# Decay exponents and the mask beyond the diagonal blocks by one 32-row product, the diagonal blocks' mask by four small products

## The edit

One product now gives all the differences of four heads: its left operand is the 32 rows of cT that belong to the chunk, its right operand the same 32 rows of a new array er. In er the first 24 rows hold minus one at their own head, three rows hold the cumulative sums themselves (put there by small DMA transfers from cT, with rows of ones against them in cT), and three rows hold -1e30 for the column blocks of 32 that are wholly masked for a row block. The triangle inside each diagonal block of 32 x 32 comes from four products of 32 rows, 32 stationary columns and 4 x 32 moving columns. GpSimd fills er in a new step, fill_er. The order of steps changes on all engines.

The diff, with ORDER cut to the whole lists of TensorE and GpSimd and the beginning of VectorE's:

```diff
     "tensor": """
-        turn_xn keep_warm turn_xn project_half project_x project_half project_x project_half project_x
-        keep_warm project_half project_x turn_xn turn_xn project_x project_x project_x project_dt turn_xn
-        turn_xn project_x project_x project_dt project_x turn_xn turn_lb turn_xn project_dt turn_xn project_x
-        project_dt project_halo turn_dt project_x turn_weights project_x project_x project_x project_x
-        project_x turn_lx turn_lx project_x project_x keep_warm turn_lb project_x project_x cumulate project_z
-        project_z project_z turn_lx turn_lx light_state light_state light_state light_state turn_lx turn_lx
-        turn_lb turn_parts turn_lx light_state turn_lx light_state light_state turn_lx turn_lx light_state
-        turn_lx project_z light_state turn_lx light_state front_e turn_ob front_x light_state light_state
-        front_x make_g front_e from_state to_state front_x diag_t diag_m front_e from_state diag_t diag_m
-        to_state front_e diag_t diag_m from_state front_e front_x front_e to_state diag_t diag_m from_state
-        front_x make_g turn_ob front_x from_state front_x diag_t to_state diag_m to_state front_e from_state
-        diag_t diag_m front_e front_x own_rows diag_t from_state turn_u diag_m to_state out_proj from_state
-        diag_t diag_m turn_u turn_u own_rows out_proj own_rows out_proj turn_u own_rows turn_qd out_proj ffn
-        turn_qd ffn keep_warm turn_qd keep_warm turn_qd ffn ffn keep_warm""",
+        keep_warm keep_warm keep_warm keep_warm turn_xn keep_warm turn_xn project_half project_x
+        project_half project_x project_half project_half project_x project_x turn_xn turn_xn project_x
+        project_x project_x project_x turn_xn project_dt turn_xn project_x project_dt project_x turn_xn
+        turn_lb turn_xn project_x project_dt turn_xn project_dt project_x turn_dt project_halo project_x
+        turn_weights project_x project_x project_x turn_lx turn_lx project_x project_x project_x turn_lb
+        project_x project_x cumulate project_z project_z project_z turn_lx turn_lx light_state light_state
+        light_state light_state turn_lx turn_lb turn_lx turn_lx light_state turn_lx light_state light_state
+        turn_lx light_state turn_lx turn_lx turn_parts light_state turn_lx light_state turn_ob light_state
+        front_x project_z light_state front_x front_e make_g from_state front_x diag_t front_e to_state
+        diag_m from_state to_state diag_t front_e diag_m front_e front_x diag_t front_e diag_m from_state
+        front_e to_state diag_t diag_m from_state front_x front_x make_g turn_ob front_x from_state to_state
+        diag_t diag_m front_e from_state diag_t to_state diag_m front_e from_state front_x own_rows diag_t
+        diag_m turn_u to_state out_proj from_state diag_t diag_m turn_u own_rows turn_u out_proj own_rows
+        out_proj turn_u own_rows turn_qd out_proj ffn turn_qd ffn keep_warm turn_qd turn_qd ffn ffn""",
     "vector": """
-        statistics statistics dve_normalise dve_normalise dve_normalise dve_normalise take_lo weight_low
-        take_lo constants weight_low statistics tap1 tap1 group_shift tap2 tap1 tap2 statistics take_lo
-        take_lo weight_round own_front weight_round tap2 weight_round tap1 group_shift tap1 tap2 tap2 tap0
...
+        statistics dve_normalise statistics dve_normalise dve_normalise dve_normalise weight_low take_lo
+        take_lo weight_low statistics tap1 tap1 group_shift tap2 tap1 tap2 statistics take_lo take_lo tap2
+        tap1 weight_round tap2 own_front tap0 group_shift weight_round tap1 weight_round tap2 statistics
+        tap1 take_lo tap1 tap2 group_shift weight_round tap1 take_lo tap2 tap2 weight_round take_lo tap1
+        weight_round take_lo tap0 constants tap1 tap2 take_lo tap2 take_dt abs_dt tap1 tap1 soften tap2 tap2
+        soften tap0 soften tap1 soften tap1 soften tap2 soften tap1 soften own_front soften tap2 soften
+        own_front soften tap1 soften tap2 soften tap2 soften tap0 soften tap1 sum_later tap2 sum_later tap1
...
     "gpsimd": """
-        fills group_rstd group_rstd weight_low group_rstd normalise weight_low tap0_add group_rstd tap0_add
-        weight_low normalise tap0_add tap0_add group_rstd weight_scale normalise weight_scale tap0_add
-        weight_scale tap0_add weight_scale tap0_add tap0_add tap0_add tap0_add parts parts parts tap0_add
-        tap0_add parts tap0_add parts tap0_add tap0_add tap0_add pool_center pool_center decayed_inputs
-        tap0_add decay_state tap0_add pool_center decayed_inputs decay_state gate rms_mean gate rms_pow
-        rms_mean rms_pow tap0_add decayed_inputs decay_state norm_u gate norm_u decay_state decayed_inputs
-        gate rms_mean decayed_inputs rms_pow decay_state norm_u rms_mean rms_pow gate norm_u rms_mean rms_pow
-        gate decay_state decayed_inputs rms_mean rms_pow gate rms_mean rms_pow tail_var tail_pow gate rms_mean
-        rms_pow add_bias tail_var dequant_mul add_bias tail_var tail_pow tail_pow tail_var dequant_mul
-        tail_pow dequant_mul add_bias add_bias""",
+        fills group_rstd group_rstd weight_low group_rstd normalise weight_low tap0_add tap0_add group_rstd
+        tap0_add weight_low normalise tap0_add group_rstd weight_scale normalise tap0_add weight_scale
+        weight_scale weight_scale tap0_add tap0_add tap0_add tap0_add tap0_add tap0_add parts parts tap0_add
+        parts fill_er parts tap0_add tap0_add tap0_add tap0_add parts pool_center pool_center pool_center
+        tap0_add decayed_inputs decay_state decayed_inputs decay_state gate tap0_add rms_mean tap0_add gate
+        rms_pow decayed_inputs rms_mean decay_state rms_pow gate norm_u norm_u decayed_inputs decay_state
+        rms_mean rms_pow gate decayed_inputs rms_mean rms_pow gate decay_state rms_mean norm_u rms_pow
+        decayed_inputs gate norm_u rms_mean rms_pow decay_state gate rms_mean rms_pow add_bias tail_var
+        tail_pow gate rms_mean rms_pow dequant_mul add_bias tail_var tail_pow tail_var tail_pow tail_var
+        dequant_mul tail_pow dequant_mul add_bias add_bias""",
...
 CB = {}
 _at = 0
 for _name, _w in (("ident", P), ("upto", P), ("one", P), ("from_", P), ("after", P), ("before", P),
-                  ("sel", W_SEG), ("conv_w", len(CONVS) * TAPS), ("conv_b", len(CONVS)),
+                  ("nsel", HEADS), ("blocks", 2 * 3), ("conv_w", len(CONVS) * TAPS), ("conv_b", len(CONVS)),
                   ("dskip", 2 * JI), ("dtbias", SETS * HEADS), ("alog", SETS * HEADS), ("takes", 2 * LIGHT),
                   ("same", LIGHT), ("front", LIGHT), ("back", 1),
                   ("nw", 2 * DI), ("bias", DM)):
...
 NCB = _at
 EARLY = CB["nw"][0]
 LATE_AT = -(-EARLY // 64) * 64
-CB_ROW = LATE_AT + -(-(NCB - EARLY) // 64) * 64
+BEYOND_AT = LATE_AT + -(-(NCB - EARLY) // 64) * 64
+CB_ROW = BEYOND_AT + 2 * P
 W_ROW = -(-KD * NPROJ // 64) * 64
 
 
...
         wqt = sb("wqt", [P, KD, DM])
         identb = sb("identb", [P, P], BF16)
         idle = sb("idle", [P, DI // 2])
-        selb = sb("selb", [P, 2, W_SEG], BF16)
+        er = sb("er", [P, HEADS, 2, P], BF16)
         negmask = sb("negmask", [P, 2, P], BF16)
         amul = sb("amul", [P, SETS * HEADS])
         mhalf = sb("mhalf", [P, Q + 1])
...
         dt_summed, later_step = sem("dt_summed"), sem("later_step")
         a_summed, sums_taken, coef_made, wl_made = sem("a_summed"), sem("sums_taken"), sem("coef_made"), sem("wl_made")
         parts_step, parts_turned, parts_taken = sem("parts_step"), sem("parts_turned"), sem("parts_taken")
+        beyond_loaded, er_filled, er_loaded = sem("beyond_loaded"), sem("er_filled"), [sem(f"er_loaded{t}") for t in range(Q)]
 
         act_center_made, pool_center_made = sem("act_center_made"), sem("pool_center_made")
         tap1_done, tap2_done = sem("tap1_done"), sem("tap2_done")
...
         qd_turned, xdT_taken, ffn_done, out_ready = sem("qd_turned"), sem("xdT_taken"), sem("ffn_done"), sem("out_ready")
         out_stored = [sem("out_stored0"), sem("out_stored1")]
 
-        CONSTS = 6
+        CONSTS = 4
         WARM_UPS = 19
         LATER_STEPS = 3 + Q - 1
+        ROWS = P // Q
         TILES = [Q, Q, Q, Q + 1]
 
         GROUPS = [(0, range(0, Q // 2)), (0, range(Q // 2, Q))] + [(g, range(TILES[g])) for g in range(1, PARTS)]
...
             sy.dma_start(wi[:, 0:piece_at(1)], w_in_t[:, 0:piece_at(1)]).then_inc(wi_loaded[0], 16)
             sy.dma_start(wi[:, piece_at(1):piece_at(2)], w_in_t[:, piece_at(1):piece_at(2)]).then_inc(wi_loaded[1], 16)
             sy.dma_start(cb[:, P:EARLY], cblock[:, P:EARLY]).then_inc(cb_loaded, 16)
+            sy.dma_start(st[:, 0, 0, 0:2 * P], cblock[:, BEYOND_AT:]).then_inc(beyond_loaded, 16)
             sy.dma_start(xl[:, 1], x_light[:, 1]).then_inc(light_loaded[1], 16)
             sy.dma_start(xh[:], x_halo).then_inc(halo_loaded, 16)
```

(104 more changed lines are left out.)

## What the kernel has to compute

```python
def segsum(a):
    T = a.shape[-1]
    c = jnp.cumsum(a, axis=-1)
    d = c[..., :, None] - c[..., None, :]
    mask = jnp.tril(jnp.ones((T, T), dtype=bool))
    return jnp.where(mask, d, -jnp.inf)

Acum = jnp.cumsum(Ab, axis=-1)
L = jnp.exp(segsum(Ab))
Yd = jnp.einsum('bcln,bcsn,bhcls,bcshp->bclhp', C, B, L, Xd)
...
out = mamba2(x, ..., W_out)                                  # forward
out_rev = mamba2(x[:, ::-1], ..., W_out)[:, ::-1]            # backward
x = x + out + out_rev
x = x + ffn(layernorm(x))      # FP6 in blocks of 32, 256 x 256 weights
```

## The kernel as it stood

| | us |
|---|---|
| median of 3 runs (lowest to highest) | 158.59 (158.39 to 158.74) |
| the profiled execution's own time | 159.23 |
| its span, slowest core | 157.4 |
| spans of the eight cores | 155.7 to 157.4 |
| TensorE busy | 142.5 |
| VectorE busy | 129.4 |
| ScalarE busy | 106.1 |
| GpSimd busy | 94.0 |

### Profiler output for the unedited kernel

How to read it: one execution, slowest core, us unless ns; L and a number is a source line. 1 busy time by engine, 2 the same in 40 slices (tenths; PEclk the granted TensorE clock), 3 DMA queues, 4 the chain that set the end, 5 groups by cost and what they waited for, 6 DMA issues and landing times.

```text
span 157.4 us, 2741 instructions; the slowest of 8 cores (155.7 to 157.4 us)
## 1 busy us (share of the span) xinstructions
PE 142.5 (91%) x811; PEld 103.7 (66%) x811; DVE 129.4 (82%) x277; ACT 106.1 (67%) x171; POOL 94.0 (60%) x116
## 2 busy tenths in 40 slices
PE   7948868997998996999999999999999999999594
PEld 2328746766886663865566677776876886988352
DVE  0389999999999999945787999998466688999962
ACT  3045979999999999599988972399995531242030
POOL 2123599989943003275633359799999883676340
PEclk9999999999999999999999999999999999999969
DMA  5799930000000000000000000000000000000021
GB/s 118 185 299 318 341 144 0 4 0 2 0 0 0 0 6 2 0 0 0 4 0 0 0 4 0 2 0 2 4 0 0 0 4 0 0 0 2 2 71 67
DMA packets 2607, 6.23 MB, mean 40 GB/s; under 512 B 288, under 2 KB 1056, under 8 KB 2592
## 3 DMA queue, kind: packets, MB, share of 16 engines
q1 hardware_dynamic: 2592, 6.04, 12.5%
HBM read 5.52 MB, written 0.52 MB: 38 GB/s over the span
## 4 chain that ended last, share of the span: by engine, by line
PE 47%; DVE 13%; issue 13%; POOL 12%; ACT 9%; DMA 4%; SPq 1%; DVEq 0%; POOLq 0%; ACTq 0%
PE bank L757 7%; PE bank L833 7%; PE bank L619 6%; DMA space_x<-x_light 4%; PE bank L809 3%; ACT bank L1345 3%; PE bank L817 3%; PE bank L748 3%; DVE bank L1062 3%; POOL space_a L1541 2%; DVE stats L936 2%; PE bank L880 2%; PE bank L796 2%; PE bank L612 2%; ACT space_a L1315 2%
## 5 line engine op out<-in xcount | busy, mean ns | idle before, releaser
L1521 POOL TENSOR_TENSOR space_o<-space_o,tap 128x512 f32<-128x512 f32 x11 | 14.2, 1288 | 21.0 <-ACT tap L1359 18.5
L619 PE MATMUL bank<-xnh,wih 128*128 128x512 f32 (+1 forms) x50 | 19.4, 388 | 3.8 <-DVE space_o L1062 1.5
L619 PE MATMUL bank<-xnl,wih 128*128 128x512 f32 (+1 forms) x50 | 17.9, 359 | 0.0
L619 PE MATMUL bank<-xnh,wil 128*128 128x512 f32 (+1 forms) x50 | 17.9, 358 | 0.0
L1345 ACT ACTIVATE bank<-bank,cb 128x512 f32<-128x512 f32 x21 | 15.6, 755 | 0.2
L833 PEld LDWEIGHTS bank<-space_x,space_a 128*128 128x128 f32 x128 | 15.0, 192 | 0.6 <-issue 0.5
L833 PE MATMUL bank<-space_x,space_a 128*128 128x64 f32 x128 | 15.2, 272 | 0.0
L619 PEld LDWEIGHTS bank<-xnh,wih 128*128 128x128 f32 x50 | 9.4, 188 | 7.9 <-issue 5.6
L1091 DVE TENSOR_TENSOR space_x<-bank,wl 128x512 f32<-128x512 f32 x12 | 8.1, 688 | 6.6 <-PE bank L757 4.8
L1400 ACT ACTIVATE space_a<-bank 128x512 f32<-128x512 f32 x16 | 9.0, 593 | 6.2 <-PE bank L799 6.2
L1062 DVE SCALAR_TENSOR_TENSOR bank<-space_a,cb,bank 128x512 f32<-128x512 f32 x18 | 13.1, 740 | 0.0
(11 more groups left out here) (215 smaller groups left out, 409.6 us busy)
## 6 DMA issues: line engine op xcount, KB each, us to landing
space_x<-x_light SPq DMA_DIRECT2D x2, 512.0 KB, 8.9
cb<-cblock SPq DMA_DIRECT2D x1, 640.0 KB, 9.5
space_o<-w_in_t SPq DMA_DIRECT2D x1, 520.0 KB, 11.0
space_x<-x_light SPq DMA_DIRECT2D x2, 256.0 KB, 4.7
space_o<-w_in_t SPq DMA_DIRECT2D x1, 512.0 KB, 7.2
xo<-x_own SPq DMA_DIRECT2D x1, 512.0 KB, 11.5
wo<-w_out_t SPq DMA_DIRECT2D x1, 512.0 KB, 8.6
out<-space_a SPq DMA_DIRECT2D x4, 128.0 KB, 1.7
```

Source lines behind the costliest of these rows:

```text
L619: done = pe.matmul(place, left[a](kk), right[b](kk), start=(at == 0), stop=(at == len(pairs) - 1))
L1521: g_.tensor_tensor(conv_of(k), conv_of(k), tap[:, i % 2, :], ALU.add).then_inc(pool_conv_done, 1)
```

## Timing with the edit

The changed kernel took 179.56 us (median of 9 runs, 173.79 to 762.21) against 158.92 us for the kernel before (10 runs, 158.39 to 203.47): 1.12 times as long, 95% interval 1.116 to 1.130. The forecast was 155.8 us, range 153.8 to 158.2.

A forecast was written before the change was run, and what follows sets the result against it. The prediction took TensorE to bound the kernel from 84 to 124 us. From 158.6 us it took 2.7 for shorter half-calls and 0.5 for the constants, added 0.4 for filling er: 155.8 us, range 153.8 to 158.2.

The forecast's parts named there:

- TensorE bounds the stretch from 84 to 124 us: 84 to 124 us: TensorE busy 40.00 of 40.00 us, VectorE 6.8 us free; 2.7 of 3.5 us saved reach the end.
- Half-calls of front_e: Sixteen half-calls in or just ahead of 84 to 124 us: each 0.22 + 0.22 us instead of 0.65, saving 3.5 us.
- Taking the constants off the early chain: Early VectorE chain: the constants step leaves, its last operation alone holding 1.19 us; transposes may take over; 0.5 us gained.
- The fill of er costs 5.2 us of GpSimd: GpSimd, 60 to 84 us: filling 2048 columns mostly hidden; delayed additions may hold up the forward convolution, 0.4 us charged.
- The twelve transfers are covered: After parts_taken: small transfers land some 1.7 us after issue, covered by two front_x, a project_z and light states.
- The way it could end slower: Before first front_x and front_e: late er fill queues adds and transfers, TensorE stands about 5 us; 160.4 us, slower 0.10.

## Looking back

### Why the prediction was wrong

It forecast 155.8 us, 3 us faster, and the kernel became 20.6 us slower. The main cause is the new order of steps: with it alone, the products of before kept, the kernel took 170.8 us against 159.1 (1.075 times as long), and 7.6 us more on cores whose clock stayed up (called undisturbed below). The order was the part of the change to which the prediction's sum gave no cost: it took the new order only as cover for the transfers.

The whole change costs undisturbed cores some 10 us (medians in the profiled executions, 166.5 against 156.4): 3.9 before light_weight, the product of 96 columns with which VectorE opens the work on the light states; 2.9 from there to the forward silu; 2.6 from there to diag_m's first product; nothing from there to its last; and 0.8 behind. The new order with the old products has the same 3.9 and 2.6, but none of the 2.9, which belong to the fill of er.

**TensorE bounds the stretch from 84 to 124 us, and VectorE has 6.8 us free in it.** The first half is right, TensorE was busy for 40.00 of 40.00 us. The second was a mean over unequal parts. From 80.6 to 108.2 us, the forward silu to the backward one, VectorE was busy for 26.20 of 27.60 us before; 6.3 of its 6.8 free us came after 108.2. This VectorE chain takes over in the new order: the same stretch (82.0 to 112.7 us in the kernel before with the new order but the step constants back near its start) is 3.1 us longer, VectorE busy for 29.27 of 30.70. The counts of its large operations are the same; its 15 taps of the backward convolution on SBUF operands took 14.0 us instead of 11.4. The groups by form of the two kernels over these stretches (busy us, mean ns), before and then the new order:

```profile
L1062 DVE SCALAR_TENSOR_TENSOR space_o<-rawo,cb,space_o 128x512 f32<-128x512 f32 x15 | 11.4, 810 | 0.0
```

```profile
L1031 DVE SCALAR_TENSOR_TENSOR space_o<-rawo,cb,space_o 128x512 f32<-128x512 f32 x15 | 14.0, 987 | 0.0
```

Before, five of them ran while GpSimd was idle (85.2 to 89.2 us) and took 0.68 us each. In the new order six run beside three centre steps and an addition of GpSimd and take 0.90 us each. VectorE's timelines, before and then the new order:

```profile
85.07 3.39 DVE L1062 SCALAR_TENSOR_TENSOR space_o<-rawo,cb,space_o 128x512 f32<-128x512 f32 x5
```

```profile
85.96 5.43 DVE L1031 SCALAR_TENSOR_TENSOR space_o<-rawo,cb,space_o 128x512 f32<-128x512 f32 x6
```

GpSimd's timeline of the new order over the same us:

```profile
84.57 3.29 POOL L1482 TENSOR_SCALAR space_o<-rawo,cb 128x512 f32<-128x512 f32 x3 [2.43 <-PE bank L717]
89.14 1.70 POOL L1490 TENSOR_TENSOR space_o<-space_o,tap 128x512 f32<-128x512 f32 x1 [1.29 <-DVE space_o L1031]
```

This overlap is read from the traces and was not isolated by a run. The new order also puts more of this work ahead of diag_m's first product: from the forward silu to it VectorE has 20 instructions in place of 17, busy for 14.11 of 15.30 us where it was 11.30 of 12.70. Moving three taps behind the first make_m, VectorE's multiplication with the decays, shortened this part by 1.2 us and lengthened the part behind it by 1.6, so that taps only move within the full stretch.

**Half-calls of front_e fall from 0.65 to 0.44 us, 3.5 us over sixteen.** They fell to 0.48, which is 2.7 us over sixteen, and nearly all of it was given back. The first full-size products behind each call of front_e took 0.15 to 0.19 us more, and the products of diag_m behind those 0.08 to 0.20, the latter for a reason that is open. Between equal points of the chain two calls together saved 0.08 us. With the new products in the old order the kernel took 161.2 us against 159.1 (1.007 to 1.021 times as long), no gain. The rate of four 128-row products of 128 columns said what a column costs, not what it costs to go from a 128-row product to a 32-row one, to a 32 x 32 one and back. The Trainium skill, TensorEngine Tiling (Array Packing), Key Properties, says that changing the tiling mode drains the engine. The trace agrees in kind: 0.32 us for 512 columns at the switch against 0.22 for the same columns without it.

**Taking the constants off the early chain gives 0.5 us.** No gain is seen. The transposes of the second light tiles start at 18.4 to 19.9 us on the eight cores of the kernel before (median 18.9) and at 18.6 to 19.8 in the changed kernel (median 19.5). And the step was moved to 40.1 us, into a stretch where VectorE is busy for 22.65 of 23.00 us, and took 2.7 us there. The prediction never asked where the step went. Put back near the start, together with a small ScalarE step, it took 0.67 us and gave the new order 1.8 us. The 1.19 us that its last operation held before were no cost of its own either. Before (VectorE, then GpSimd), and then with the step back near the start:

```profile
13.36 1.27 DVE L914 TENSOR_SCALAR amul<-amul 128x40 f32<-128x40 f32 x1
```

```profile
13.28 1.32 POOL L1455 TENSOR_TENSOR wil<-space_o,wih 128x512 fp32r<-128x512 f32 x1 [3.49 <-ACT wih L1274]
```

```profile
13.67 0.18 DVE L883 TENSOR_SCALAR amul<-amul 128x40 f32<-128x40 f32 x1
```

It takes 0.18 us, and over a microsecond when a GpSimd instruction of such a length has begun just before it; at 41.9 us in the new order it took 1.03 beside one of 1.05.

**The fill of er costs 5.2 us of GpSimd, mostly hidden, 0.4 us in all.** It took less, 3.60 us, and cost more, because the cost was not GpSimd's. VectorE's light_weight, with two inputs in SBUF, started 0.12 us behind it and was held to about its end, 3.60 us in place of 0.46. With the fill in eight pieces, light_weight took 0.60 us and an undisturbed core ended 2.0 us sooner. The Trainium skill, SBUF — State Buffer, in "SBUF: two separate sides", says that a VectorE instruction with two SBUF inputs and a GpSimd instruction that reads SBUF contend for a pair of ports, which the one that starts first holds for its whole length. The trace agrees: 3603 ns beside the fill's 3604.

**The twelve transfers are covered.** Right. Without them undisturbed cores took 166.7 to 167.1 us, with them 166.4 to 166.6.

**The way it could end slower** named the late fill and the transfers, which would leave TensorE standing ahead of the forward half for about 5 us, at 160.4 us. A late forward half was the right picture, the causes were not: TensorE never waited for er, and GpSimd's additions were not what held VectorE.

**TensorE's clock.** The prediction left it out. About 10 of the 20.6 us are there, the distance from an undisturbed core to the slowest. With the fill in eight pieces, one core held its clock while seven did not; windows of core 0 and then of core 4 (length; busy us of TensorE, its weight loads, VectorE, ScalarE, GpSimd; granted clock, DMA share, GB/s):

```profile
100.00:109.00 9.00, 8.19 (x56) 5.25 (x55) 9.00 (x12) 3.03 (x7) 5.90 (x6) 1.00 0.01 3
109.00:112.00 3.00, 3.00 (x22) 2.17 (x21) 3.00 (x5) 1.33 (x3) 2.81 (x2) 0.66 0.00 0
112.00:121.00 9.00, 9.00 (x41) 5.01 (x40) 4.98 (x7) 4.64 (x7) 4.78 (x7) 0.50 0.00 1
```

```profile
100.00:109.00 9.00, 8.52 (x63) 5.82 (x64) 9.00 (x14) 2.90 (x7) 5.70 (x6) 1.00 0.01 3
109.00:112.00 3.00, 3.00 (x30) 2.25 (x28) 3.00 (x4) 1.82 (x5) 3.00 (x4) 1.00 0.00 0
112.00:121.00 9.00, 8.98 (x64) 6.51 (x64) 5.96 (x9) 8.11 (x11) 6.74 (x8) 1.00 0.01 3
```

TensorE, waiting for VectorE now and then, was idle for 0.81 and 0.48 of 9 us. Then the first fell to the 1.2 GHz level, though TensorE was busy throughout, and did 41 products where the other did 64. They ended 7 us apart (171.7 and 164.6 us). The kernel before has no idle TensorE from 84 to 124 us and a clock of 1.00. But gaps alone don't decide it: in the changed kernel itself, with the fill in one piece, an undisturbed core is idle for the same 0.81 of these 9 us and keeps a clock of 1.00. What makes one core fall and not its neighbour stays open, as does how much of the time would come back with the gaps filled; neither was tried.

What else stays open: with the new order and the constants near the start an undisturbed core takes 162.2 us, still 5.8 us above the 156.4 of before. 1.7 of these lie ahead of light_weight, 2.6 between the forward silu and diag_m's first product, the rest behind. The slower taps account for 2.6 us of VectorE's time by the trace; which of the many small moves makes the rest was not split further.

### What to carry to other kernels

When a change touches several things at once, price the reordering too: for every step that moves, look at what its engine does at the new place, because a step of 1 to 3 us is free in a gap and costs its whole length in a full chain. Read "free time" of the engine that is second in line from the part of the stretch that sets the order, not from the whole stretch. A long GpSimd instruction should be priced by what VectorE does in that time, and cut into short ones if it cannot be placed elsewhere. Before an instruction's long duration is taken for its own cost, look at what the other engine ran beside it. And compare lengths of stretches rather than starts: here the starts differ by 1.6 us between cores of one execution, more than the gain that was looked for.

### What the runs showed of the hardware

- A VectorE product of 96 columns on SBUF operands took 3603 ns beside a GpSimd instruction of 3604 ns, 600 ns beside pieces of 0.6 us, 457 ns in the kernel before, where it began 0.35 us ahead of the end of a GpSimd addition, and 252 ns in the new order without a fill, between two GpSimd instructions.
- A VectorE TENSOR_SCALAR of 40 columns took 1.27 us beside a GpSimd instruction of 1.32, 1.03 beside one of 1.05, and 0.18 just ahead of one.
- Going from 128-row products to a 32-row and four 32 x 32 ones and back: the 512 columns of the 32-row product took 0.32 us of the chain, and the products behind 0.15 to 0.19 us more.
- A transfer of eight rows of cT into one row of er kept the issuing queue for 0.635 us, twelve of them for 8.25 us; the loads at the start of that kernel took 0.33 to 0.90 us each, mostly 0.43.
- TensorE fell to half clock for 13 us or so on some cores, within a stretch in which it was busy throughout, behind one with 0.8 us idle in 9; other cores with the same idle time did not fall.
